# Last stage of a four-stage attention kernel: its steps in another order

### Which function is being tuned?

```python
    # end of the third operator
    fused = jax.nn.silu(combined @ ff_w1.T + ff_b1) @ ff_w2.T + ff_b2
    final = fused @ out_w.T + out_b
    final = final.transpose(0, 2, 1).reshape(b, c, h, w)
    final = group_norm(final, post_g, post_b)
    return final + residual
...
    # the fourth operator, on the result
    xf = x.reshape(B, C, N)
    q = jnp.einsum('oc,bcn->bno', Wq, xf) + bq
    k = jnp.einsum('oc,bcn->bon', Wk, xf) + bk[None, :, None]
    v = jnp.einsum('oc,bcn->bon', Wv, xf) + bv[None, :, None]
    energy = jnp.einsum('bno,bom->bnm', q, k)
    attention = jax.nn.softmax(energy, axis=-1)
    out = jnp.einsum('bcm,bnm->bcn', v, attention).reshape(B, C, H, W)
    return gamma[0] * out + x
```

### Which lines change?

A table of shifts in slots is added to `closing_steps`. Each step's time is moved by its kind's shift (with piece numbers where given), but never ahead of an earlier step of the same kind; then the list is sorted again. No instruction is added or removed and no wait is changed, except that the counts in the waits follow the new list. The largest shifts: `final` 4.3 later, `sums` 4.3 sooner, `load` 3 sooner, `zb` 2.3 sooner, `ratio` 2.1 sooner, `invstore` 2 sooner, `silu` 1.35 later, `qk` 1 to 1.3 sooner, `dsum` 1 sooner.

```diff
--- before.py
+++ after.py
@@ -1538,6 +1538,14 @@
                                                    op0=ALU.add, op1=ALU.mult).then_inc(gated_ready, 1)
 
 
+LAST_MOVED = {
+    ("bound",): -0.26, ("dsum",): -1, ("esum", 0, 1): -0.78, ("esum", 0, 2): -0.09, ("evac", 0): -0.6, ("evac", 1): -0.5, ("factors",): 0.18,
+    ("final",): 4.3, ("invstore",): -2, ("load",): -3, ("norm",): 0.4, ("pair", 4): 0.1, ("pv", 1, 2): 0.32, ("pv", 1, 3): -2, ("qk", 0): -1,
+    ("qk", 1): -1.3, ("ratio",): -2.1, ("reach",): 0.4, ("recip",): 0.1, ("scales",): 0.3, ("score", 0, 0): -0, ("score", 0, 3): -0.3,
+    ("score", 1, 2): -0.1, ("silu",): 1.35, ("split",): 0.7, ("stack",): -0.1, ("stats",): 0.2, ("store",): 1.22, ("sums",): -4.3, ("turn",): 0.3,
+    ("v", 1): 0.1, ("wide",): 0.74, ("zb",): -2.3,}
+
+
 def closing_steps():
 
 
@@ -1582,7 +1590,12 @@
         add(start + 15.0, "zb", b)
         add(start + 16.1, "final", b)
         add(start + 16.2, "store", b)
-    return [step for _, _, step in sorted(at)]
+    last, out = {}, []
+    for when, n, step in sorted(at):
+        kind = step[0]
+        last[kind] = when = max(when + LAST_MOVED.get((kind, *step[2:]), 0.0), last.get(kind, -1e9))
+        out.append((when, n, step))
+    return [step for _, _, step in sorted(out)]
 
 
 OPENED = {("load", 0), ("load", 1), ("silu", 0), ("w23", 0, 0), ("w23", 0, 1), ("stats", 0), ("group", 0), ("factors", 0), ("z", 0)}
```

### What did one profiled run look like?

The page is one execution under the profiler, slowest core; times in us unless marked ns, Lnnn a source line. Parts: engine busy times, 40 slices in busy tenths (PEclk is TensorE's granted clock), DMA queues, the critical chain, the costliest instruction groups (busy, mean ns, idle before and its releaser), DMA issues. The chain is left out here.

```text
span 4570.8 us, 68664 instructions
## 1 busy us (share of the span) xinstructions
PE 4112.8 (90%) x25550; PEld 1200.8 (26%) x25550; DVE 3567.2 (78%) x4190; ACT 3115.3 (68%) x5561; POOL 1527.3 (33%) x850
## 2 busy tenths in 40 slices
PE   4999999999998775799999999999999999768888
PEld 1222222222222722122222222222222222123333
DVE  7999999999995376788777777887777788377774
ACT  1888888888888354467777777777777777434443
POOL 1111111111110033144433345444333453247776
PEclk6999999999999887899999999999999999879999
DMA  2322322322321254112122121121221210112221
GB/s 61 54 57 55 68 57 49 74 57 48 76 53 41 79 194 147 29 37 49 33 44 50 45 46 40 44 50 32 46 50 44 47 39 18 50 47 80 71 75 54
DMA packets 144281, 261.96 MB, mean 57 GB/s; under 512 B 58192, under 2 KB 58192, under 8 KB 143824
## 3 DMA queue, kind: packets, MB, share of 16 engines
q1 hardware_dynamic: 143952, 257.61, 21.9%
HBM read 155.13 MB, written 85.13 MB: 53 GB/s over the span
## 5 line engine op out<-in xcount | busy, mean ns | idle before, releaser
L833 DVE TENSOR_REDUCE c_mx<-banks 128x2 f32<-128x1024 f32 x1280 | 1524.5, 1220 | 347.3 <-PE banks L548 192.1
L699 ACT ACTIVATE c_e<-banks 128x512 f32<-128x512 f32 x2560 | 1388.3, 595 | 595.3 <-PE banks L582 326.4
L833 DVE TENSOR_REDUCE a_mx<-banks 128x2 f32<-128x1024 f32 x1024 | 1208.4, 1218 | 62.9 <-PE banks L548 52.9
L699 ACT ACTIVATE a_e<-banks 128x512 f32<-128x512 f32 x2048 | 1111.0, 594 | 178.1 <-PE banks L572 156.0
L597 PE MATMUL banks<-c_e,c_vs 128*32 128x512 f32 x4096 | 546.2, 605 | 0.0
L597 PE MATMUL banks<-a_e,a_vs 128*32 128x512 f32 x4096 | 546.0, 605 | 0.2 <-ACT a_e L699 0.2
L493 POOL TENSOR_TENSOR c_esum<-c_e,c_esum 128x1024 f32<-128x1024 f32 x217 | 511.8, 2359 | 34.9 <-ACT c_e L699 10.4
L548 PE MATMUL banks<-a_stack 48*128 48x512 f16 x2048 | 391.3, 391 | 77.4 <-DMA a_stack<-k_halves 25.4
L572 PE MATMUL banks<-a_stack 50*128 50x512 f16 x2048 | 399.5, 387 | 47.9 <-ACT a_e L699 34.8
L572 PE MATMUL banks<-c_stack 50*128 50x512 f16 x2048 | 398.6, 386 | 45.5 <-ACT c_e L699 36.0
L548 PE MATMUL banks<-c_stack 48*128 48x512 f16 x2048 | 377.0, 387 | 23.4 <-DVE c_mx L833 17.0
(11 more groups left out here) (356 smaller groups left out, 4439.1 us busy)
## 6 DMA issues: line engine op xcount, KB each, us to landing
a_stack<-q_halves SPq DMA_DIRECT2D x96, 128.0 KB, 4.3
a_stack<-k_halves SPq DMA_DIRECT2D x96, 128.0 KB, 7.3
c_stack<-q_halves SPq DMA_DIRECT2D x96, 128.0 KB, 4.2
c_stack<-k_halves SPq DMA_DIRECT2D x96, 128.0 KB, 7.1
early_x<-in_x SPq DMA_DIRECT2D x16, 512.0 KB, 8.9
a_res<-in_x SPq DMA_DIRECT2D x16, 512.0 KB, 4.1
q_halves<-a_parts SPq DMA_DIRECT2D x16, 512.0 KB, 2.9
k_halves<-a_parts SPq DMA_DIRECT2D x16, 512.0 KB, 3.8
```

Of the source, the lines that this page charges most:

```text
L699: nc.scalar.activation(e[q % 4][:, 2 * i + h, :], bank_of(n - 1 + h), ACT.Exp).then_inc(st_free, 1)
L833: nc.vector.tensor_reduce(mx[j % 2][:, :, i, qc, half], slot[:, :, :], AX.X, ALU.max).then_inc(mr_free, 1)
```

### What were the times without the change?

| what | us |
|---|---|
| median of 3 runs | 4583.27 |
| lowest and highest | 4574.16, 4586.37 |
| the profiled execution | 4572.62 |
| its span | 4570.8 |
| TensorE busy | 4112.8 (90%) |
| VectorE busy | 3567.2 (78%) |
| ScalarE busy | 3115.3 (68%) |
| GpSimd busy | 1527.3 (33%) |

### Faster or slower?

Run time went down by 1.7%.

The changed kernel takes 4498.51 us (median of 4 runs, 4496.6 to 4506.99) against 4580.12 us before (median of 4). The ratio is 0.9831, 95% interval 0.9818 to 0.9844: 1.7% faster, some 80 us (81.6 between the medians, 77 by the ratio), five times the 16 us that I forecast.

The account below looks back on a forecast made before the run. The prediction took TensorE as the last stage's busiest engine, held up at bound and turn. Of up to 32 us it counted half, about 16, and nothing for filling and tail: 4583 - 16 = 4567 us, range 4543 to 4590.

Parts of the forecast that it names:

- where the waits were: Last stage, TensorE: bound waits for the maxima reduction (21.3 us), turn for negm (10.7 us), twelve times each in 400 us.
- up to 32 us are within reach: Last stage's steady part: the new order acts on both TensorE waits, at bound and turn, for up to 32 us.
- The 48 us that I worked out from one stretch of 50 us: TensorE's idle time over 400 us of the last stage, from 44.02 of 50 us busy: about 48 us.
- I count nothing there: Filling the last stage and its tail keep nearly the same order, so no gain is counted there.
- VectorE will form new waits elsewhere, and I count half: Last stage: VectorE, with two banks for maxima, forms new waits, leaving about 16 of 32 us.
- the sums' transfer as a danger: SyncE's queue: sums' transfer waits for dsum ahead of the stack, which may land late: 4600 us; chance of slower 0.14.
- The landing of 2 us in that sum: Stack transfers, issues ending at 4308.2: estimated 2 us landing leaves 1.7 us before the first pair matmul at 4311.87.
- Norm behind factors on GpSimd: Last stage, GpSimd: rival that norm ahead of factors holds back the group norm by 2.36 us; no chance given.

### Why the prediction had the direction right and the size wrong

I forecast 4567 us, from 4543 to 4590, and measured 4498.51.

**The main cause.** The last stage was a loop in which TensorE, the busiest engine, stopped each time because VectorE or GpSimd was busy with work that could wait. Five moves together let it run without a stop: the final sum later, silu later, the bank steps' order, ratio sooner, the sums' transfer sooner. With these five alone (the store moved along with the final sum) the kernel takes 4499.97 us, an image 27.4 us; the changed kernel takes 4498.51 and 27.3, the kernel before 4575 to 4580 and 33.0. TensorE is busy 50.00 of 50 us where it was busy 44.02. Per image 3.54 us of waits went, 1.1 us of matmuls at the lower clock, and 1.1 us of busy time that the new order of the matmuls saves at the same clock.

**Right: where the waits were.** I read that TensorE waits at the 128x2 bound matmul for the maxima reduction (21.3 us in twelve) and at the turn transpose for negm (10.7 us in twelve), and that moving the final sum out of VectorE's dense stretch would help. With the final sum (and its store) moved alone the wait at bound fell from 2.07 to 0.33 us and the kernel took 4553 us. The direction was no luck, then: the two waits that I named did go.

**Wrong: "up to 32 us are within reach".** I took the sum of the two named waits as the most that the change could give, and this is the step that failed. The steady part alone gave 58.2 us. Four things were missing.

- The named waits were not quite the whole idle time. Over the same 400 us TensorE idled 38.8 us, not 32. (The 48 us that I worked out from one stretch of 50 us were too many, and the sum did not use them.) Per steady image it was 3.54 us, against the 2.7 us that 32 us in twelve images make.
- It priced a wait at its own length. Behind the 2.07 us wait the granted clock stood at 0.50 in two of three images, and such an image took 33.6 us instead of 31.9 with the same idle time: 1.1 us per image on average.
- It left the busy time as it was. At full clock TensorE was busy 28.36 us per image before, still 28.36 with the final sum moved alone, and 27.27 in the changed kernel. In the other kernels with the new order of the bank steps an image at full clock had 27.3 to 27.7 us of busy time, and with the old order put back in the changed kernel 28.1 to 28.2. So the gain goes with that order; why isn't shown.
- It put filling and end of the stage at nothing ("I count nothing there"), with no more reason than that their order stays nearly the same. They gave 17.8 us, 10.8 at the start and 7.0 at the end. In the first distance between images the clock stood at 0.50 for about 20 us before and 10 after.

**Wrong: "VectorE will form new waits elsewhere, and I count half".** In the full order TensorE has no new wait. A half is about what one gets from part of the change. With the final sum, silu and bank steps moved the kernel took 4539 us, because TensorE's stop went from bound to w23 (the product with the folded weights). Half a rearrangement moves the stop; the whole of it removes it. Halving was no reading of the profile: the order of both lists was there to be gone through for each engine.

**Wrong: the sums' transfer as a danger.** I named its place ahead of the stack's twelve transfers as the strongest way to slower, 4600 us. It was worth 44 us the other way: added to a kernel with the four other moves it brought 4543.91 down to 4499.97. Behind the stack's issues the small transfer there was issued 8.1 us after its data was ready (4.7 us in the kernel before, where VectorE did not yet wait for it). The reciprocal waited 21.7 us in nine images, and with it the final sum, V's copy, the last maxima and negm, for which TensorE waited 22.6 us. That the stack, begun later, would still land in time I had reckoned rightly: no pair matmul waited for it in the steady part. The landing of 2 us in that sum was an estimate, and the traces give no landing time for the stack's transfers.

**Not seen: silu and ratio.** I did not mention silu's 1.35 slots, though the timeline of before shows its two operations right ahead of the reduction that bound waits for. With silu alone put back, the kernel takes 4576.69 us, as much as the kernel before: all of the gain is gone. Nor did I mention ratio. It has 0.7 us of work on GpSimd (0.19 and 0.55 us), and its worth lies in what it holds back: GpSimd waits in it for the bound, and its row sums begin after silu and not beside it. With ratio alone put back the kernel takes 4539.25 us, and silu's second operation 3.25 us instead of 1.23.

**VectorE beside GpSimd.** The same operation s (two inputs in SBUF, 128x1024 fp32) took 1225 ns in the kernels where GpSimd did not run a row sum when it began, and 3243 to 3254 ns where it did in every image (2.7 to 3.0 us on average in two more, where it met GpSimd's split); in the longest it ended 1.1 us, about its own length, after that row sum. The other way round, in the changed kernel, ratio's second operation on GpSimd began 0.09 us after s, took 1.54 us instead of 0.55 and ended 0.40 us after s. The maxima reduction, which reads PSUM, took 1216 to 1221 ns in all kernels, and the reduction of z, which reads SBUF, 1202 to 1210 ns, also where GpSimd was busy when it began. The Trainium skill, page "SBUF — State Buffer", section "Who interferes with whom", says that VectorE with two SBUF inputs contends with a GpSimd instruction that reads SBUF, for one shared pair of ports, and that the one that comes second is blocked until the first has ended, whereas a VectorE reduction does not contend on this chip. These numbers agree with each part of that. The same section says "PE and ACT never wait on anyone", meaning for ports: TensorE's 1.81 us at w23 were a wait for the blocked operation's result.

**The parts don't add.** The gain from moving the final sum is 23 us alone and 53 us in company; the bank steps cost 44 us alone and are worth 54 us in company; ratio is worth nothing without the sums' transfer and 41 us with it. A loop whose busiest engine is stopped at one place per image gives the full price only when the last stop goes. Norm behind factors on GpSimd, which I held to be a rival cause after the result, is not needed: the five moves reach the time without it. What the remaining shifts (loads, split, zb, norm, factors, wide) are worth together is the distance between 4499.97 and 4498.51 us, which the intervals don't resolve.

### What carries over to other kernels?

Take an engine's idle share in its stage, over several images and not the sum of its named waits, as the first term of what a reordering can give. Add what the lower clock behind a wait costs, by comparing images with and without it, and look at filling and end of the stage by themselves. Even that is no ceiling: here the busy time at full clock fell as well. Then go through every engine's order for work that nobody waits for (here silu, the final sum, twelve large transfers) standing ahead of a short step that frees a bank or feeds the next stage. Moves of this kind are to be tried together: taken one by one they may give little, or cost 1% as the bank steps did, because the stop only changes its place. Where GpSimd and VectorE both work from SBUF, which of them begins first belongs to the order too; a short GpSimd step that waits for the right event can keep them apart.

### What did the runs show of the hardware that I had not expected?

- A VectorE operation with two SBUF inputs grew from 1.23 to 3.25 us by a GpSimd sum of 2.3 to 2.6 us that began 0.45 us before it. A VectorE operation with one large input (u, 0.74 us) grew to 2.17 us beside one; its second operand is one value per partition.
- A wait of 2.07 us of TensorE was followed by a stretch at clock 0.50 in six of ten images; each of these images took 1.7 us longer than one without it. With that wait down to 0.33 us the clock of the steady part was 1.00. In the changed kernel with the old bank steps a single wait of 1.5 us (1.8 us idle in all) was enough in every other image.
- TensorE's busy time per image differed by 1.1 us at the same full clock (28.36 and 27.27 us), mostly with the order of the bank steps.
- Ten to twelve transfers issued in a row held a 0.6 us issue back by 8.1 us in SyncE's queue. Moving it ahead of them was worth 44 us once the four other moves were made.
